# Banded self attention: half of the transposed scores copied by ScalarE and given their bias by GpSimd

**Profiler page.** The page is one execution under the profiler, slowest core; times in us unless marked ns, Lnnn a source line. Parts: engine busy times, 40 slices in busy tenths (PEclk is TensorE's granted clock), DMA queues, the critical chain, the costliest instruction groups (busy, mean ns, idle before and its releaser), DMA issues. The chain is left out here.

```text
span 3783.2 us, 61506 instructions
## 1 busy us (share of the span) xinstructions
PE 3059.7 (81%) x20602; PEld 2196.7 (58%) x20664; DVE 1986.8 (53%) x6216; ACT 1473.7 (39%) x3514; POOL 471.7 (12%) x439
## 2 busy tenths in 40 slices
PE   7999798687599997894786868972999597788875
PEld 5777565486477775563454645652777465555542
DVE  3444455302344444556884755545222465689974
ACT  4666344111256553552112534530222132655523
POOL 0000111000000001000001002121100200534420
PEclk9999999655799998997888979985999798899985
DMA  2000100113200000001001000000000000000000
GB/s 87 1 0 0 53 18 11 67 67 111 81 17 1 0 0 25 1 0 35 0 0 39 1 8 1 0 31 0 25 24 25 20 1 6 6 6 6 3 1 22
DMA packets 25828, 75.81 MB, mean 20 GB/s; under 512 B 10923, under 2 KB 12210, under 8 KB 20918
## 3 DMA queue, kind: packets, MB, share of 16 engines
q1 hardware_dynamic: 25654, 73.67, 5.4%
HBM read 71.57 MB, written 2.10 MB: 19 GB/s over the span
## 5 line engine op out<-in xcount | busy, mean ns | idle before, releaser
L2698 DVE SCALAR_TENSOR_TENSOR x_res<-l2f_ps_y,l2f_by_e,x_res 128x256 f32<-128x256 f32 x128 | 56.0, 478 | 235.4 <-PE l2f_ps_y L2554 235.4
L2818 POOL TENSOR_TENSOR l3x_e<-l3x_e,l3x_low 128x512 f32<-128x512 f32 x96 | 161.0, 1712 | 138.0 <-DVEq L3007 138.0
L669 DVE CUSTOM_DVE_ANT_0 l1a_s_sb<-l1a_ps_s,causal 128x128 f32<-128x128 f32 (+1 forms) x256 | 81.2, 355 | 155.3 <-PE l1a_ps_s L485 152.1
L603 ACT ACTIVATE l1a_p_sb<-l1a_s_sb,l1a_row_min 128x128 f32<-128x128 f32 (+1 forms) x256 | 114.3, 447 | 97.4 <-DVE l1a_row_min L669 97.2
L659 DVE TENSOR_TENSOR l0a_s_sb<-l0a_s_sb,causal 128x128 f32<-128x128 f32 x256 | 63.3, 289 | 154.9 <-ACT l0a_s_sb L592 154.9
L2886 PE MATMUL l3x_ps_o<-l3x_e,l3x_v 128*32 128x256 f32 x512 | 100.3, 437 | 52.2 <-DVE l3x_e L2980 52.2
L2980 DVE TENSOR_TENSOR l3x_e<-l3x_e,l3x_share 128x512 f32<-128x512 f32 x128 | 140.2, 1151 | 0.8
L3003 DVE TENSOR_TENSOR arena<-l3x_e,arena 128x1024 f32<-128x1024 f32 x96 | 121.5, 1266 | 32.7 <-ACT l3x_e L2943 25.3
L1389 DVE CUSTOM_DVE_ANT_0 l1x_masked<-l1x_pair,l1x_table 128x256 f32<-128x256 f32 x256 | 90.7, 420 | 80.5 <-PE l1x_pair L1107 80.2
L1389 DVE CUSTOM_DVE_ANT_0 l0x_masked<-l0x_pair,l0x_table 128x256 f32<-128x256 f32 x256 | 90.7, 420 | 70.0 <-PE l0x_pair L1107 69.5
L2871 PE MATMUL l3x_ps_s<-l3x_qt,l3x_kt 128*128 128x256 f32 x512 | 121.0, 397 | 4.3 <-ACT l3x_v L2926 4.3
(11 more groups left out here) (705 smaller groups left out, 7618.1 us busy)
## 6 DMA issues: line engine op xcount, KB each, us to landing
l0f_w<-in_l0f_w_first SPq DMA_DIRECT2D x16, 1024.0 KB, 6.7
l0f_w<-in_l0f_w_second SPq DMA_DIRECT2D x8, 1024.0 KB, 5.8
l2f_wd<-in_l2f_wd SPq DMA_DIRECT2D x8, 768.0 KB
arena<-in_l0f_w_slot SPq DMA_DIRECT2D x2, 2048.0 KB, 8.0
arena<-in_l2f_wu SPq DMA_DIRECT2D x4, 682.0 KB
arena<-in_l2a_rpb SPq DMA_DIRECT2D x1, 2144.0 KB
l2a_rpb_t<-in_l2a_rpb_t SPq DMA_DIRECT2D x1, 2144.0 KB, 8.3
x_res<-in_x_tiles SPq DMA_DIRECT2D x1, 2048.0 KB, 7.3
```

What stands on the lines that cost most here:

```text
L603: last = act.activation(to, src, ACT.Exp, scale=-1.0, bias=row_min[:, h % RING, i:i + 1], accum_out=row_sum[:, h % RING, i:i + 1])
L669: last = dve.tensor_tensor_reduce(s_sb[:, h % 2, i, 0:KEYS[i]], ps_s[h % 2][:, i, 0:KEYS[i]], nbias[:, table, i, 0:KEYS[i]], 1.0, 3e38, AL ...
L2818: pool.tensor_tensor(at, at, low[:, :, :], ALU.subtract).then_inc(sub_done, 1)
```

**Timings so far.**

| what | value |
|---|---|
| time, median of 3 runs (lowest to highest) | 3788.21 us (3786.82 to 3792.43) |
| profiled execution: its own time, its span | 3784.91 us, 3783.2 us |
| 2060 to 2235 us (the loop of the stage): TensorE, VectorE, ScalarE, GpSimd busy | 145.31, 127.23, 87.26, 11.29 us of 175 |
| 2100 to 2187 us (its steady part): the same | 74.49, 61.91, 45.35, 7.52 us of 87 |
| granted TensorE clock, 2100 to 2187 us | 1.00 of full speed |

**Computes.**

```python
qkv = (x @ qkv_w.T + qkv_b).reshape(B, L, 3, HEADS, HEAD_DIM).transpose(2, 0, 3, 1, 4)
q, k, v = (qkv[0] * SCALE, qkv[1], qkv[2])
...
attn = jnp.einsum('bhld,bhlkd->bhlk', q, kg) + rpb[:, bidx][None]   # 16 heads, 13 keys each
attn = jax.nn.softmax(attn, axis=-1)
out = jnp.einsum('bhlk,bhlkd->bhld', attn, vg)
out = out.transpose(0, 2, 1, 3).reshape(B, L, C)
return out @ proj_w.T + proj_b
```

**Change tried.** VectorE adds the bias to the first half of a group's transposed scores only. The second half is copied from PSUM to `biased[1]` by ScalarE, GpSimd adds the table there in place, and ScalarE then takes the exponential of both halves. GpSimd's adds are placed behind its `bring` of a batch element: the last group of the element before the one in work, then three groups of the next. The release of PSUM buffers follows the new readers.

```diff
+        rpb_loaded, rpb_added = sem("rpb_loaded"), [sem(f"rpb_added{i}") for i in range(2)]
+        t_copied = sem("t_copied")
...
+            def add_rpb(g, tt):
+                pool.wait_ge(t_copied, g + 1)
+                pool.tensor_tensor(biased[1][:, :, :], biased[1][:, :, :], rpb_t[:, 4 * tt + 2:4 * tt + 4, :], ALU.add)\
+                    .then_inc(rpb_added[1], 1)
+            def rounds_of(b, first=0, last=GROUPS):
+                if a.mask == "window":
+                    for t in range(first, last):
+                        add_rpb(b * GROUPS + t, t)
...
+                if not first:
+                    rounds_of(b - 2, 3, 4)
+                rounds_of(b - 1, 0, 3)
...
+                if kind == "t" and a.mask == "window":
+                    wait_past(pe, t_copied if other_half else rpb_added[0], count + 1)
...
-                if a.mask != "window":
-                    act.wait_ge(t_done, g + 1)
+                act.wait_ge(t_done, g + 1)
+                if a.mask == "window":
+                    act.activation(biased[1][:, :, :], pairs[PAIRS_OF["t", tt][1]][:, :, 0:a.t_width], ACT.Copy)
+                    act.drain().then_inc(t_copied, 1)
                 for half in range(2):
                     if a.mask == "window":
-                        act.wait_ge(rpb_added, g * 2 + half + 1)
+                        act.wait_ge(rpb_added[half], g + 1)
                         src = biased[half]
...
                 dve.wait_ge(t_done, g + 1)
-                for half in range(2):
-                    wait_past(dve, exp_done, (g - 1) * 2 + half + 1)
-                    dve.tensor_tensor(biased[half][:, :, :], pairs[PAIRS_OF["t", tt][half]][:, :, 0:a.t_width],
-                                      rpb_t[:, 4 * tt + 2 * half:4 * tt + 2 * half + 2, :], ALU.add).then_inc(rpb_added, 1)
+                wait_past(dve, exp_done, (g - 1) * 2 + 1)
+                dve.tensor_tensor(biased[0][:, :, :], pairs[PAIRS_OF["t", tt][0]][:, :, 0:a.t_width],
+                                  rpb_t[:, 4 * tt:4 * tt + 2, :], ALU.add).then_inc(rpb_added[0], 1)
```

More of the change, by code:

```diff
@@ L871, in attention16_stage @@
         mask_begun, peaks_begun = sem("mask_begun"), sem("peaks_begun")
-        rpb_loaded, rpb_added = sem("rpb_loaded"), sem("rpb_added")
-        t_taken = rpb_added if a.mask == "window" else exp_done
+        rpb_loaded, rpb_added = sem("rpb_loaded"), [sem(f"rpb_added{i}") for i in range(2)]
+        t_copied = sem("t_copied")
         copied = {n: sem(f"{n}_copied") for n in "qk"}
@@ L1011, in batch @@
                     crossing(b - 1)
+                if not first:
+                    rounds_of(b - 2, 3, 4)
+                rounds_of(b - 1, 0, 3)
             if a.rope:
                 crossing(-1)
+            if a.mask == "window":
+                pool.wait_ge(rpb_loaded, 16)
             if a.bias:
@@ L1024, in _ @@
                     batch(g * 2 + par, par)
+            rounds_of(B - 2, 3, 4)
+            rounds_of(B - 1)
             rstd_on_pool(core, pool, mv, rstd, stats_ready, rstd_ready, 1, NT - QT)
@@ L1043, in banks_free @@
                 count = (b + back) * GROUPS + t
-                wait_past(pe, s_taken if kind == "s" else t_taken, count * 2 + other_half + 1)
+                if kind == "t" and a.mask == "window":
+                    wait_past(pe, t_copied if other_half else rpb_added[0], count + 1)
+                else:
+                    wait_past(pe, s_taken if kind == "s" else exp_done, count * 2 + other_half + 1)
             def turn_x(b, before):
@@ L1140, in scores_t @@
                     pe.wait_ge(s_taken, B * GROUPS * 2)
-                    pe.wait_ge(t_taken, g * 2)
+                    if a.mask == "window":
+                        pe.wait_ge(rpb_added[0], g)
+                        pe.wait_ge(t_copied, g)
+                    else:
+                        pe.wait_ge(exp_done, g * 2)
                 else:
```

**Forecast.** TensorE was taken as the fullest engine, its gaps set by a ring buffer ScalarE empties in program order. Slips of 0.6, 1.45 and 0.2 us, put at about 2.1 per batch, times eight gave 17 us: 3805 us, range 3795 to 3819.

**After the run.** Change in run time: +0.53%.

The changed kernel takes 3807.38 us (median of 5 runs, 3805.3 to 3810.45) against 3786.97 us before (5 runs): a ratio of 1.0053, 95% interval 1.0038 to 1.0067, that is 20.4 us more. The profiled execution took 3805.3 us, with a span of 3803.2 us, 20.0 us more than the one before.

A forecast was written before the change was run, and what follows sets the result against it.

The forecast's parts named there:

- The chain and its parts: On ScalarE: copy 0.63 us, handovers 0.25 together, GpSimd add 1.33, second exponential; 2.85 us in all.
- The first group: Its copy queues behind the query emptying on ScalarE, so its value products on TensorE slip about 1.45 us.
- VectorE's relief: One 0.71 us add per group leaves VectorE; the freed time was to return little.
- The 1.12 us gap: TensorE gap put down to VectorE; it precedes a group whose peaks follow the output add, not the bias add.
- 2.1 us per batch element, times eight: Slips of key emptying, first group and GpSimd's bring-in together, over eight batches: 17 us.
- a slip of 0.6 us in the key emptying: After the last group's longer chain, ScalarE's key emptying slips about 0.6 us, and TensorE's query projection with it.
- 0.2 us for the rows: GpSimd brings in the next batch only behind its third add, which may cost another 0.2 us.
- The two middle groups: Between first and last group of a batch; they wait for VectorE anyway and lose nothing.
- The way to the other side: VectorE's relief closes the 1.12 us gap, slips absorbed: 9 us gained, 3779 us; faster by over 0.2%: chance 0.06.

**Why the prediction was right, and which of its sizes were off.**

Of the 20.0 us between the two profiled executions 15.7 lie in the changed stage, and their main cause is this: GpSimd's add makes ScalarE's work on a head group 2.73 us long instead of 1.20, and TensorE waits for its end. With the copy kept and only GpSimd's add left out (the second half without its bias), the stage fell from 246.4 to 234.9 us (230.7 before the change), and a middle batch element at full clock from 24.15 to 24.42 us to 23.02, against 22.99 to 23.30 before. So it is the add with its handovers that costs most, 11.5 us of the 15.7. The copy alone costs nothing in elements at full clock, but with it the clock fell in two of the five middle elements (24.65 and 24.66 us).

**The chain and its parts.** The prediction put copy, handovers, GpSimd's add and second exponential at 2.85 us; the trace shows 2.73, with 0.62 for the copy and 1.32 for the add, forecast at 0.63 and 1.33. The 0.25 us for both handovers came from no row; they took about 0.13 (the copy ended at 2140.34, GpSimd's add ran from 2140.44 to 2141.76, and the second exponential started at 2141.79). The Trainium skill, GPSIMD Engine Reference, section "3.1 Elementwise — side-by-side cycle accounting", states about 2.6 cycles per element for a two-input add, which at the 1.2 GHz of its section "1. Specifications" gives an estimate of 1.16 us for 536 elements; the trace's 1.32 us is longer, and it decides.

**The first group.** The prediction said that its copy would queue behind the query emptying and hold up the value products by about 1.45 us. The trace shows a wait of exactly 1.45 us, where there was none. The exactness is partly luck: the prediction had the chain 0.12 us too long, and it set the chain's end against the start of the value products, 2131.65, without the 0.25 us that lie between the last exponential and them (2131.40 to 2131.65). With the first group alone on the new route a middle element took 23.95 us on average, against 23.13 before and 24.29 (at full clock) with all four groups: the first group carries 0.8 of the 1.16 us. It isn't the whole 1.45, since the wait also covers for shorter waits behind it, as the 0.23 us before the value projection, which are gone: from the first group's value products to the third's TensorE needs 9.88 us instead of 10.47.

**VectorE's relief.** The prediction said that it returns little. With VectorE relieved and nothing put on other engines (the second half without bias), the stage took 230.0 us against 230.7. The 1.12 us gap ahead of the transposed scores stayed at 1.09: VectorE only waited longer for the output product, 1.20 us instead of 0.58, and from the end of that product to the transposed scores, by way of the residual add, the statistics and the peaks, TensorE needed 3.0 us with and without the relief.

**The step that was mis-sized: 2.1 us per batch element, times eight.** Its terms were a slip of 0.6 us in the key emptying, 1.45 us in the first group and 0.2 us for the rows; they add up to 2.25, not 2.1. A middle element lost 1.16 us (24.29 against 23.13 on average, at full clock), and each of the three was too large. The first group's 1.45 us cost 0.8, as said. The key emptying behind the last group slips by 0.4 us: it starts 2.79 us behind the end of that group's transposed scores instead of 2.41. With the first group back on VectorE and the other three on the new route a middle element took 23.51 us on average, 0.4 more than before. GpSimd's later bringing in of rows was to cost 0.2 us and costs nothing: TensorE does wait 0.66 us for them, but with the rows brought in earlier it waited 0.94 us for VectorE's peaks instead, and the elements at full clock stayed at 24.14 to 24.39 us. The two middle groups lose nothing, as the prediction said: with the first group back on VectorE, their value products start 5.47 and 4.99 us behind those of the group ahead, against 5.48 and 4.99 before.

**What the sum left out.** It treated all eight elements alike, but the first has no work of an earlier element with which TensorE could fill a gap (216 matmuls in its window against 252 in a middle one before the change). There the third group's value products waited 1.22 us instead of 0.44, and right behind that wait the clock fell to its lower level: the element took 27.38 us instead of 22.61, at a granted clock of 0.81 instead of 0.92. With the old route for the first three groups of that one element, it took 23.28 us at 0.93, the stage 240.7 and the kernel 3802.7 us (3789.2 before, on the same chip). The end looks alike: in the last element, with no next one to fill the gaps, the second and the fourth group's value products wait 1.21 and 2.92 us instead of 0.45 and 2.17, with the lower clock level right behind the first of these waits, and the last two elements with the stage's end took 3.6 us longer; if the seventh lost 1.16 us as the middle ones did, an estimate, the last lost 2.4. So it is in part luck that 2.1 us times eight, 17 us, came near the 15.7 us of the stage: an overrated middle (7.1 us in five elements, where the sum has 10.5) made up for an underrated start (4.8 instead of 2.1). The last 4.3 us between the two profiles lie in stages that the change doesn't touch, and such stages differ by 3 to 6 us among the kernels profiled here (l1f 267.2 to 270.1, l2x 269.6 to 275.4).

**The way to the other side**, the 1.12 us gap closing and the slips being absorbed, didn't happen: the gap isn't VectorE's bias add to close.

**A shared port?** The Trainium skill, Perfetto Trace Analysis, section "Optimizing Scalar/DVE Operations", warns that GpSimd and VectorE share a read port, so that moving work between the two may not help. This trace shows no such cost. VectorE's subtraction of the peaks from the queries, which in the element shown runs beside GpSimd's add (2131.95 to 2132.36 and 2131.99 to 2133.32), takes 0.414 us on average as before, its bias add 0.717 us against 0.711, and GpSimd's add 1.314 to 1.333 us in all 32 places. What is lost here is the length of a chain.

**What stays open.** Why the clock falls in some middle elements and not in others (none before the change, one after it, and some in three of its six variants, but none with the first group alone on the new route, which has the same 1.45 us wait) isn't settled, and the 3.6 us of the last two elements were not taken apart by a run.

**What to carry to other kernels.**

Work taken off an engine is worth what the waits that end on it are worth; here VectorE, busy for 62 of 87 us, returned nothing when it was relieved. Moving an add to GpSimd by way of a copy lengthens the chain of the engine that consumes it, so look at where that engine works without idle time and what stands waiting behind it: in this kernel the place was right behind the query emptying. And cost the first pass of a pipelined loop by itself: with no older work to fill the gaps, the same delay is paid in full there, and the clock may be lost with it.

**What was not expected of the hardware.**

TensorE's clock fell behind a rather short wait. In the first element TensorE idled 1.22 us ahead of the third group's value products, and the projection behind them took 3.39 us instead of 1.89. It had waited in that element before, 2.69 us ahead of the first group's value products, with a fall of the clock behind it that every kernel here shows, the one before the change too (2.11 us). The same happened in the two other kernels that had the third group of this element on the new route with GpSimd's add (1.21 and 1.22 us), and in none of the five that had a wait of 0.40 to 0.46 us there, the kernel before among them. In the second to the seventh element of the four kernels with the first group on the new route and GpSimd's add, a wait of 1.44 to 1.46 us was followed by a fall in 5 of 24 places, and in the kernel without GpSimd's add a wait of 0.64 us was followed by one in every second element, three of six (24.65 and 24.66 us instead of 23.02 in the two that can be measured from key emptying to key emptying).
